# First stage of an attention and feed-forward kernel: four row tiles to a batch, feed-forward rows moved to the pipeline, part of the transposes by DMA

## The diff under test

Groups of four tiles are handled as batches: the small per-row steps work on columns of four rows at once, placed at fixed banks of a group (`STAT_SLOTS`, `NORM_SLOTS`). Eight x buffers replace four, six product banks replace four. The first loads are two x tiles and the identity; GpSimd casts the weights and issues some of the loads and the query stores. From tile 8 on, normalised rows are transposed by DMA. The feed-forward rows are made in the pipeline, two tiles ahead, from x loaded again; their quantised form is transposed by DMA straight into the tile buffer. The tail of the first stage makes the second norm's factors for 16 tiles in one go.

```diff
+NORM_SLOTS = ((8,), (4,), (1, 11), (7,), (2,), (3,), (), ())
+STAT_SLOTS = ((4, 5, 6, 7), (0, 1, 2, 3, 7, 9, 11), (0, 4, 6, 8, 10), (0, 2, 4, 6, 10, 12),
+              (0, 1, 4, 6), (0, 2), (), ())
...
-            x = [sb(es_a, f"x{i}", [128, H], F32) for i in range(4)]
+            x = [sb(es_a, f"x{i}", [128, H], F32) for i in range(8)]
...
+                    for t in range(2):
+                        load_x(t)
                     e.dma_start(out=identb[:], in_=d["ident_b"]).then_inc(a_c, 16)
+                    load_x(2)
+                    load_x(3)
+                    load_wk(0)
+                    load_wk(1)
...
+                    for t in range(8, NT_K):
+                        g = t // 4
+                        e.wait_ge(a_xn, applied(t))
+                        if t % 4 == 0:
+                            e.wait_ge(a_mm, bank0(g - 1))
+                        for h in range(2):
+                            e.dma_start_transpose(
+                                out=xnT_v(g)[:, 4 * h:4 * h + 4, (t % 4) * 128:(t % 4 + 1) * 128],
+                                in_=big1[:, t * 1024 + h * 512:t * 1024 + (h + 1) * 512]).then_inc(a_xt[g % 2], 16)
...
+                @blk.gpsimd
+                def _(e):
                     for pi in range(8):
+                        e.wait_ge(a_wk[pi], 16)
+                        e.tensor_copy(wk[:, pi * 1024:(pi + 1) * 1024], stage_k(pi)).then_inc(a_wkc, 1)
...
-                    e.wait_ge(a_c, 64)
+                    e.wait_ge(a_c, 16)
                     for t in range(4):
                         xn_transposes(t)
-                    for n in range(32):
-                        product(n, 0, wk, a_wkc)
-                        if n + 4 < NT_K:
-                            xn_transposes(n + 4)
-                        product(n, 1, wk, a_wkc)
-                        if n < 16:
-                            product(n, 0, wq, a_wqc)
-                            product(n, 1, wq, a_wqc)
-                            xq_transposes(n)
+                    for g in range(8):
+                        for s in range(banks(g)):
+                            product(g, s)
+                            if g == 0 and s in TR_SLOTS[g]:
+                                xn_transposes(4 * g + 4 + TR_SLOTS[g].index(s))
...
+                    for g in range(8):
+                        for s in range(banks(g)):
+                            evict(g, s)
+                            t = stat_tile(g, s)
+                            if t is not None:
+                                row_stats(t)
+                            b = norm_batch(g, s)
+                            if b is not None:
+                                norm_rin(4 * b, 4)
+                            b = norm_batch(g, s - 1) if s else None
+                            if b is not None:
+                                norm_bias(4 * b, 4, b + 2)
...
+                        if 16 <= i + 2 < 32:
+                            t = i + 2
+                            e.wait_ge(p_f, 8 * i + 8)
+                            e.wait_ge(p_cx, t - 15)
+                            for h in range(2):
+                                e.dma_start_transpose(
+                                    out=tin[t % 2][:, h * 512:(h + 1) * 512].rearrange("p (s q) -> p s q", s=4),
+                                    in_=xqb[t % 2][:, h * 512:(h + 1) * 512]).then_inc(p_in[t % 2], 16)
...
+                    for f in range(16):
+                        e.wait_ge(p_ln, f + 1)
+                        e.tensor_tensor(out=l2[f % 2], in0=l2[f % 2], in1=gamma, op=ALU.mult).then_inc(p_gm, 1)
+                        e.wait_ge(p_gm, f + 1)
+                        e.tensor_tensor(out=l2[f % 2], in0=l2[f % 2], in1=beta, op=ALU.add).then_inc(p_bt, 1)
+                        if f + 2 < 16:
+                            e.wait_ge(p_qx, f + 1)
+                            load_row(f + 2)
...
+                            if 16 <= i + 2 < 32:
+                                if c == (4 if i < 16 else 3):
+                                    row_scale(i + 2)
+                                if c == (5 if i < 16 else 4):
+                                    row_centre(i + 2)
```

More of the change, by code:

```diff
@@ L33 @@
 MV = 0
[L34 to L52, removed]
+RSD = 64
+NMR = 96
+RS2 = 128
+NM2 = 144
+RIN = 160
+W2A, W2B = 192, 208
+A127 = 224
+RQ = 240
+C0 = 256
+MAGP = 260
+EB = 262
+QM = 264
+LS = 265
+RL = 266
+TOT = 268
+MW = 270
+SW = 272
+HM, HA = 274, 275
+SX2 = 276
+SC2 = 278
+AMX = 280
+SX = 282
+TR_SLOTS = ((11, 12, 13, 14),)
+STAT_SLOTS = ((4, 5, 6, 7), (0, 1, 2, 3, 7, 9, 11), (0, 4, 6, 8, 10), (0, 2, 4, 6, 10, 12),
+              (0, 1, 4, 6), (0, 2), (), ())
+NORM_SLOTS = ((8,), (4,), (1, 11), (7,), (2,), (3,), (), ())
 ABS_STEP = (1, 1, 2, 2, 2, 2, 2, 1)
@@ L127, in build_nc, with mv, mean, var @@
             wq = big1[:, 24576:32768]
-            gamma = big0[:, 20480:22528].bitcast(F32)
-            beta = big0[:, 22528:24576].bitcast(F32)
-            ln2 = [big0[:, 24576 + i * 2048:24576 + (i + 1) * 2048].bitcast(F32) for i in range(4)]
             qst_v = qst[:].rearrange("p (t f) -> p t f", t=4)
[L133 to L136, removed]
+            def mv(t, n):
+                return st[:, MV + 2 * t:MV + 2 * (t + n)].rearrange("p (t s) -> p t s", s=2)
+            def mean(t, n):
+                return mv(t, n)[:, :, 0]
+            def var(t, n):
+                return mv(t, n)[:, :, 1]
+            PB, TB = pb[0:6], pb[6:8]
+            a_c = sem("a_identity_loaded")
+            a_b = sem("a_biases_loaded")
+            a_x = [sem(f"a_x_loaded{i}") for i in range(8)]
+            a_x2 = [sem(f"a_x_loaded_by_pool{i}") for i in range(8)]
+            a_tab2 = [sem(f"a_table_loaded_by_pool{i}") for i in range(4)]
             a_wk = [sem(f"a_wk_loaded{i}") for i in range(8)]
@@ L216, in _, with load_tab @@
-                    e.wait_ge(a_xsp[0], 16 * 8)
-                    e.wait_ge(a_xsp[1], 16 * 8)
+                        if 8 <= t < 12 and t % 4 >= 2:
+                            e.wait_ge(a_xnv, t - 9)
+                        elif 8 <= t:
+                            e.wait_ge(a_xn, applied(t - 8))
+                        e.dma_start(out=x[t % 8][:], in_=d["x_keys"][t * 128:(t + 1) * 128, :]).then_inc(a_x[t % 8], 16)
+                    def load_tab(g, b):
+                        if g:
+                            e.wait_ge(a_ev, bank0(g) - 8 + 2 * b + 2)
+                        e.dma_start(out=tab[b][:], in_=d["rope_c"][4 * g + b]).then_inc(a_tab[b], 16)
@@ new lines, in _ @@
+                    load_wk(1)
+                    e.dma_start(out=bk[:], in_=d["bk_c"]).then_inc(a_b, 16)
+                    load_tab(0, 0)
+                    load_wk(2)
+                    load_wk(3)
+                    load_tab(0, 1)
+                    load_wk(4)
+                    load_wk(5)
+                    load_tab(0, 2)
+                    load_wk(6)
+                    load_wk(7)
+                    load_tab(0, 3)
+                    e.dma_start(out=bq[:], in_=d["bq_c"]).then_inc(a_b, 16)
@@ new lines, in _ @@
+                    load_x(4)
+                    load_wq(0)
+                    load_x(5)
+                    load_wq(1)
+                    load_x(6)
+                    load_wq(2)
+                    load_x(7)
+                    for pi in range(3, 8):
+                        load_wq(pi)
+                    for t in range(8, 12):
+                        load_x(t)
+                    for b in range(4):
+                        load_x(12 + b)
+                        load_tab(1, b)
@@ new lines, in _, with load_x, load_tab @@
+                @blk.gpsimd
+                def _(e):
+                    for pi in range(8):
+                        e.wait_ge(a_wk[pi], 16)
+                        e.tensor_copy(wk[:, pi * 1024:(pi + 1) * 1024], stage_k(pi)).then_inc(a_wkc, 1)
+                    for pi in range(8):
+                        e.wait_ge(a_wq[pi], 16)
+                        e.tensor_copy(wq[:, pi * 1024:(pi + 1) * 1024], stage_q(pi)).then_inc(a_wqc, 1)
+                    def load_x(t):
+                        e.wait_ge(a_xn, applied(t - 8))
+                        e.dma_start(out=x[t % 8][:], in_=d["x_keys"][t * 128:(t + 1) * 128, :]).then_inc(a_x2[t % 8], 16)
+                    def load_tab(g, b):
+                        e.wait_ge(a_ev, bank0(g) - 8 + 2 * b + 2)
+                        e.dma_start(out=tab[b][:], in_=d["rope_c"][4 * g + b]).then_inc(a_tab2[b], 16)
+                    for g in range(4):
+                        if 1 <= g <= 3:
+                            for j in range(4):
+                                load_x(12 + 4 * g + j)
+                        for b in range(4):
+                            e.wait_ge(a_ev, 16 * g + 8 + 2 * b + 2)
+                            e.dma_start(out=q_d[4 * g:4 * g + 4, :, b * 256:(b + 1) * 256].rearrange("t p f -> p t f"),
```

(182 more changed lines are left out.)

270 lines of the change are left out of this document (66 added, 204 removed).

## The program it belongs to

```python
xn = layernorm(x)                              # eps 1e-5, no gain
q, k, v = xn@Wq.T + bq, xn@Wk.T + bk, xn@Wv.T + bv
q = q*t + rotate_every_two(q)*t;  k = k*t + rotate_every_two(k)*t
attn = softmax(q @ k.T / sqrt(512)) @ v
h = layernorm(xn) * gamma + beta               # a second norm, on xn
h = act_quant(h) @ weight_quant(w1).T / scales + b1    # rows to -128..127, weights to -1..1
y = act_quant(gelu(h)) @ weight_quant(w2).T / scales + b2
out = x + attn + y
```

## Where the time went without the edit

| | |
|---|---|
| time, median of 3 runs | 1306.54 us (1291.3 to 1373.31) |
| the profiled execution | 1283.51 us |
| its span, slowest core | 1281.9 us |
| TensorE busy over the span | 1162.5 us, 91% |
| VectorE, ScalarE, GpSimd busy | 745.6, 451.6, 200.7 us |
| first and last piece of the chain between the stages | from 282.44 us; first products of the pipeline from 292.26 us |
| TensorE in the slices of 32 us, tenths | 0 2 8 8 9 9 9 8 9 7 9 9 ..., then 9 |

### One profiled run, no edit

How to read it: one execution, slowest core, us unless ns; L and a number is a source line. 1 busy time by engine, 2 the same in 40 slices (tenths; PEclk the granted TensorE clock), 3 DMA queues, 4 the chain that set the end, 5 groups by cost and what they waited for, 6 DMA issues and landing times.

```text
span 1281.9 us, 19038 instructions; the slowest of 8 cores (1268.7 to 1281.9 us)
## 1 busy us (share of the span) xinstructions
PE 1162.5 (91%) x5634; PEld 532.9 (42%) x5634; DVE 745.6 (58%) x1493; ACT 451.6 (35%) x755; POOL 200.7 (16%) x249
## 2 busy tenths in 40 slices
PE   0288999897999999999999999989999999999997
PEld 0134444342444444444444444434444444444443
DVE  2788886632345444777777772445555445555542
ACT  1445664412344433221222122323443333443332
POOL 1444520003012112222232220000000000000000
PEclk9979999998999999999999999989999999999999
DMA  8534555429599999999999977473333432333433
GB/s 283 178 99 124 151 179 171 148 75 255 99 271 285 270 240 287 231 237 218 239 242 237 239 187 242 102 182 83 79 85 89 107 80 74 83 86 87 91 91 83
DMA packets 202726, 211.07 MB, mean 165 GB/s; under 512 B 146816, under 2 KB 155008, under 8 KB 202624
## 3 DMA queue, kind: packets, MB, share of 16 engines
q1 hardware_dynamic: 179680, 129.10, 39.9%
q0 software_dynamic: 22944, 80.75, 22.7%
HBM read 142.68 MB, written 33.55 MB: 137 GB/s over the span
## 4 chain that ended last, share of the span: by engine, by line
PE 58%; DMA 8%; DVE 4%; issue 4%; ACT 2%; SPq 0%; DVEq 0%; POOL 0%; ACTq 0%; POOLq 0%
PE pb L634 28%; PE pb L618 27%; DMA stg<-w_c 4%; PE pb L655 3%; DMA w1q_sp<-stg 2%; DMA pt<-pr 2%; ACT pr L874 1%; DVE fb L697 1%; DVE stg L772 1%; DVE stg L767 1%; DMA xr<-b_bc 1%; ACT ob L884 0%; ACT stg L903 0%; SPq L545 0%; PE pb L646 0%
## 5 line engine op out<-in xcount | busy, mean ns | idle before, releaser
L634 PE MATMUL pb<-big,pt 128*128 128x512 bf16 (+1 forms) x2048 | 477.6, 382 | 12.7 <-DMA pt<-pr 12.7
L618 PE MATMUL pb<-big,tin 128*128 128x512 bf16 (+1 forms) x2048 | 481.3, 383 | 3.8 <-DVE fb L697 2.7
L634 PEld LDWEIGHTS pb<-big,pt 128*128 128x128 bf16 x2048 | 201.3, 98 | 258.1 <-issue 19.6
L618 PEld LDWEIGHTS pb<-big,tin 128*128 128x128 bf16 x2048 | 201.3, 99 | 246.8 <-issue 13.3
L720 DVE SCALAR_TENSOR_TENSOR fb<-pb,st,big 128x512 f32<-128x512 f32 x128 | 96.1, 751 | 193.1 <-PE pb L618 186.4
L874 ACT ACTIVATE pr<-fb,st 128x512 bf16<-128x512 f32 x128 | 90.6, 710 | 256.0 <-DVE st L705 255.8
L895 ACT ACTIVATE fb<-fb 128x512 f32<-128x512 f32 x128 | 80.3, 628 | 258.4 <-DVE fb L720 258.4
L697 DVE TENSOR_SCALAR_CACHE_REDUCE fb<-pb 128x512 f32<-128x512 f32 x128 | 87.6, 687 | 106.2 <-PE pb L618 95.8
L249 PE MATMUL pb<-xnT,wk 128*128 128x512 bf16 x512 | 122.3, 389 | 2.0 <-ACT xnT L398 2.0
L584 POOL DMA_DIRECT2D stg<-w_c x128 | 69.9, 547 | 306.1 <-DVE stg L772 135.5
L890 ACT ACTIVATE pr<-fb,st 128x512 f16<-128x512 f32 x128 | 93.5, 800 | 28.1 <-DVE st L742 28.1
(11 more groups left out here) (71 smaller groups left out, 763.2 us busy)
## 6 DMA issues: line engine op xcount, KB each, us to landing
stg<-w_c POOLq DMA_DIRECT2D x128, 512.0 KB, 6.2
x<-x_keys SPq DMA_DIRECT2D x32, 512.0 KB, 4.6
tab<-rope_c SPq DMA_DIRECT2D x32, 256.0 KB, 4.9
xr<-x_keys SPq DMA_DIRECT2D x16, 512.0 KB, 6.5
partial<-xr SPq DMA_DIRECT2D x16, 512.0 KB, 5.7
xr<-partial SPq DMA_DIRECT2D x16, 512.0 KB, 4.3
out<-xr SPq DMA_DIRECT2D x16, 512.0 KB, 3.1
big<-wk_c SPq DMA_DIRECT2D x8, 512.0 KB, 18.1
```

The lines of the kernel that those rows point to most:

```text
L618: mm = e.matmul(FB[k % 4][:], tin[t % 2][:, j * 128:(j + 1) * 128], (big0[:, c * 4096 + j * 512:c * 4096 + (j + 1) * 512] if t < 16 else w ...
L634: mm = e.matmul(OB[h][:], pt[:, c * 512 + s * 128:c * 512 + (s + 1) * 128], (big1[:, c * 4096 + s * 1024 + h * 512:c * 4096 + s * 1024 + ( ...
```

## Measured

Change in run time: -4.0%.

The kernel after takes 1243.81 us (median of 4 runs; the kernel before 1303.33 us over its 4), a ratio of 0.9601 with a 95% interval of 0.953 to 0.9672: faster by 4%. In some executions the cores of one die run at a lower clock and the time is some per cent longer; the medians here count every execution, the ratios only those without it. The profiled execution took 1241.61 us; the spans of its cores are 1221.6 to 1240.0 us.

The account below looks back on a forecast made before the run. TensorE was taken to bound the pipeline, so the gain had to come from the first stage: 60 us less there, 5 us lost in the feed-forward, from 1290 us to 1235 us, range 1210 to 1262.

Parts of the forecast that it names:

- the pipeline is bound by TensorE, and the gain must come from the first stage of some 282 us: Whole kernel: TensorE is busy 100 us of 100 in the feed-forward, 22 of 30 early in the first stage.
- products start near 22 us and the stage ends near 220 us, 60 us earlier: First stage: products start once the first weights are cast, then run nearly without a break; 60 us less.
- The sum itself, 22 + 183 of products + 4 for transposes + 10 for cold clock and short waits: First stage's end, about 220 us: start, TensorE's products (122.3 + 60.8), transposes left in between, cold clock and short waits.
- Where the 60 us were said to lie: First stage, near 95 us besides products: start, transposes (21.5 us), waits of 31.9 us for a constant, 42.2 us for normalisation.
- 31.9 us of waiting for a constant queued behind the weights: First stage, before TensorE's transposes: 31.9 of 74.2 us idle; the change sends only the identity ahead.
- the 9.8 us of transposes: First stage: the feed-forward rows leave it with their 128 transposes, 9.8 us.
- GpSimd's operations hold up VectorE's small steps: First stage: the per-tile chain of small VectorE steps is held up while GpSimd's 2.4 us operations run.
- the DMA transposes fit: First stage: eight were issued in 11.3 us, a group lasts 15 us of products or more, so they should fit.
- 10 us for cold clock and short waits: First stage: allowance of 10 us within the sum of about 220 us.
- 5 us of loss in the feed-forward: Feed-forward: added transposes and 4.8 us on GpSimd per tile mostly hide, VectorE being busy 54 us of 100; 5 us lost.
- The forecast of 1235 us: Whole kernel: from 1290 us, between the profiled execution and the median, to 1235 us; faster by over 2%: 0.94.

## Review

### Why the prediction was right, and where its terms were off

**The main cause of the 4%** is that the feed-forward rows left the first stage. In the kernel before, with these rows alone taken out of it, the stage ended at 238 instead of 280 us in the mean of the cores, and the kernel took 1251.97 us, a ratio of 0.9681. GpSimd's multiplications and additions for them were the larger part by the stage's end: without these 32 operations alone it ended at 254 to 255 us (ratio 0.9688). The new pipeline, in which the rows are made now, took 16 us longer for its feed-forward, so the move is worth less than the stage alone shows.

- *That the pipeline is bound by TensorE, and the gain must come from the first stage of some 282 us:* right. The stage ends at 217 to 232 us by core; the feed-forward has 465 matmuls in 100 us before and after.
- *That products start near 22 us and the stage ends near 220 us, 60 us earlier:* right in size. The first product came at 19.6 to 21.8 us, though not by the path that was named: the first weights were cast at about 15 us, and the product waited for the transposes of the first four tiles. The mean of the eight last products is 224 us. On the slowest core it is 232 us.
- *The sum itself, 22 + 183 of products + 4 for transposes + 10 for cold clock and short waits:* met in part by luck. The 183 us contain stretches of the kernel before at a lower clock; on core 0 of the kernel after the products cost 174.4 us. These 9 us and the 10 paid for 20.6 us of waiting for DMA transposes, for which the sum had no term. (The rest of the first stage, 282 less 183, is 99 us and not 95; nothing hangs on it.)
- *Where the 60 us were said to lie:* the weights of the parts were wrong. The prediction told of 31.9 us of waiting for a constant queued behind the weights as if that time were there to be won. With the constants loaded first the kernel gained 0.65%: the first transpose came 10 to 13 us earlier, but waits for normalised tiles grew from 42.2 to 66.3 us on the same core, and its stage ended 8.8 us earlier. VectorE was busy 26 to 27 us of 30 there, so the wait for the constant had covered a chain that was itself the limit. Of the rows' removal the prediction counted only the 9.8 us of transposes by a number; removing the rows was worth 42 us. That GpSimd's operations hold up VectorE's small steps it did name, without a price: 26 us.
- *The rest of the change* (batches of four, casts on GpSimd, more banks and buffers): the kernel before with the rows left out and the constants loaded first ended the stage at 234 us; the kernel after with all transposes on TensorE ended it at 208. TensorE's waits for normalised tiles were 43.3 us in the first (core 1) and 15.8 us in the second (core 5), nearly all of that at the start. These 26 us were not split further. In the order in which they were tried, the rows (42), the constants (4), this rest (26) and the DMA transposes with what the clock cost beside them (16 lost) make up the 56 us by which the stage ended earlier in the mean.
- *That the DMA transposes fit, as eight were issued in 11.3 us and a group lasts 15:* this step failed. They were timed where the DMA engines were a third busy. In the first stage they share them with tiles, tables and stores, at shares of 0.7 to 0.99 on core 4. The first eight took 17 to 21 us to issue, and landing took 6.5 us in the median and up to 14.3 on core 4, against 2.3 us in the feed-forward. On core 0 a group's buffer came free at 153.3 us and its products began at 174.9, 21.6 us later, while the group before it lasted 14.0. That the load on the DMA engines is what slows them was not varied by itself. Queue and TensorE of core 0:

```profile
73.84 19.85 SPq L251 DMA_TRANSPOSE xnT<-big  x8
```

```profile
95.67 16.15 PE L310 MATMUL pb<-xnT,wk 128*128 128x512 bf16 x64 [12.79 <-DMA xnT<-big]
...
125.47 13.98 PE L310 MATMUL pb<-xnT,wk 128*128 128x512 bf16 x64
```

  TensorE waited 7.0 to 28.5 us for them on the eight cores. After the wait of 12.8 us the next 64 products took 16.15 us instead of 13.98, at a granted clock of 0.70 from 95.6 to 103.0 us, a mean that lies between the two levels of 1.2 and 2.4 GHz; TensorE had stood idle for those 12.8 us before. With all transposes put back on TensorE the kernel took 1224.89 us instead of 1243.81, and the stage ended 9 to 25 us earlier. On core 0 that is the transposes: 20.6 us of waiting went, 24 tiles of some 0.45 us on TensorE came, and the stage ended 9.7 us earlier. On core 4, which had waited only 10.9 us, the 24.6 us are nearly all the clock: its products cost 198.1 us at a clock near 0.81 and 174.4 us in the other kernel. An execution of the kernel after in which no core had so low a clock (means of 0.972 to 0.982) still took 1241.58 us. Whether the DMA transposes bring the low clock about was not tried.
- *10 us for cold clock and short waits:* too little on cores 4 and 5, which ended the stage last. On core 4 the granted clock was 0.78 to 0.85 from 30 to 210 us, and the products cost 198.1 us instead of 183.1. Core 0, whose eight matmuls to a bank took 1.73 us as in the pipeline, waited longer for transposes (20.6 us) and still ended its stage 14 us earlier.
- *5 us of loss in the feed-forward:* mis-sized. It took 487 to 494 us instead of 470 to 477. The steady part hides the added work as forecast; nearly all of the loss is waits at the change from attention. The waits of TensorE there, after (core 4, from 760 us) and before (core 2, from 800 us):

```profile
PE pb L709 <- DMA pt<-pr: 14.3, 2, 11.9
PE pb L730 <- DVE obT L941: 4.2, 1, 4.2
```

```profile
PE pb L634 <- DMA pt<-pr: 6.2, 2, 3.9
PE pb L655 <- DVE obT L843: 2.4, 2, 1.4
```

With 2.6 us of waiting for a bias just before 760 us these are 21.1 us against 8.6, which is 12.5 of the 12.7 us between these two cores. The transposes of the last attention tile stand in one queue behind a load that waits for a store, and the chain of the kernel after shows that store just ahead of them. It took 14.46 us, where the stores of this kind took 6.3 us in the median:

```profile
749.83 14.46 DMA partial<-xr
...
764.35 0.33 SPq L575
...
764.84 4.03 DMA pt<-pr
```

That the added rows delay this store was not tried. In the kernel before without rows in the first stage, whose pipeline is the old one, the feed-forward took 469 to 477 us. So the 16 us by which the mean of the cores rose come with the new pipeline, whose main difference is the row work.

The forecast of 1235 us came out 9 us low. About 5 us of this are its starting point: it began at 1290 us, while 1243.81 us at a ratio of 0.9601 put the kernel before at 1295.5. The gain was forecast as 55 us and came out as about 52. That is closer than its terms: by the means of the cores the stage ended 4 us later than 220 and the feed-forward lost 16 instead of 5 us, 15 us on the wrong side. What made up for it is the attention part, of which the forecast said nothing: it took 512.0 us, against 516.5 in the traced execution of the kernel before and 521 to 525 in the four other runs with the old pipeline. Why it became shorter no run tells.

### What to carry to other kernels

An idle time that ended with a constant's arrival is worth only what the next link of the chain lets through: look at how busy the engine behind it is before counting the wait as a gain. Where an operation of VectorE takes several times its shortest time, look for GpSimd's operations beside it; here 32 of them cost the stage 26 us. Price a DMA transpose where it will run, at that stage's DMA share, and compare it with TensorE's own: 24 tiles of eight transposes cost TensorE some 11 us here, and the waits for DMA were 18.2 to 28.5 us on six of the eight cores (10.9 and 7.0 us on the two at the lower clock).

### What the runs showed of the hardware

- VectorE's casts waited for GpSimd's operations. A timeline of the kernel before, GpSimd and then VectorE:

```profile
74.98 2.35 POOL L230 TENSOR_TENSOR big<-big 128x1024 f32<-128x1024 f32 x1 [3.45 <-ACT big L419]
77.48 2.61 POOL L232 TENSOR_TENSOR big<-big 128x1024 f32<-128x1024 f32 x1
```

```profile
76.58 4.06 DVE L361 CAST big<-big 128x1024 bf16<-128x1024 f32 x2
80.56 0.74 DVE L299 SCALAR_TENSOR_TENSOR big<-pb,bk,tab 128x512 bf16<-128x512 f32 x1
```

  Two casts that take 0.69 us each without GpSimd beside them took 4.06 us here (1.31 and 2.84), and each ended about 0.55 us after one of the two GpSimd operations. The row maximum, beside the same operations, stayed at 1209 ns. In the feed-forward of the kernel after, which now has GpSimd's operations, the subtraction on the hidden rows rose from a mean of 287 to 650 ns between 900 and 1100 us, and TensorE lost nothing by it. The Trainium skill, "SBUF — State Buffer", section "SBUF: two separate sides", says that GpSimd and VectorE share a pair of ports by an exclusive lock, held for a whole instruction; the trace agrees.
- A granted clock of 0.81 of 2.4 GHz, neither of the two levels 1.2 and 2.4, held on cores 4 and 5 of the kernel after through most of the first stage while TensorE was busy 28 to 30 us of 30, and on cores 0 and 1 with the constants first. Cores 6 and 7, on the die of 4 and 5, had 1.00 from 30 to 60 us. With all transposes on TensorE all eight cores had 1.00 from 30 to 210 us, with TensorE as busy. The Trainium skill, "TensorE: Matmul & The Clock Gate", Part 1, tells of a limiter on peak current that sets a whole die to 13/16 of the clock; the value agrees, the whole die does not. Why it held on these cores stays open.
